# The tail of the attention: output weight and operands loaded in the last turn, 16 rows left behind the last sums, X reloaded last, products of the third group moved ahead

## The edit

Each quarter of the output weight is loaded by a DMA of its own from the last steps of turn 31 on, into the space of XAL as its last queries are done. Three chunks of the operands of groups 0, 1 and 2 are loaded in the draining turn. Of the last chunk, 112 rows are loaded once the 31st store has landed, and the last 16 rows after the 32nd, from ACT's queue, which also makes that store. X comes in four loads on SP's queue, group 1 in the draining turn, the others behind the reload of the last terms, between the weight pieces and operands. The three early chunks of group 1 are summed in banks 0 to 3 and added to X at once, which frees the banks for those of group 2; the last chunk of group 1 is then a sum of its own in banks 4 to 7. The order after the last rows is group 0, 2, 1, 3.

```diff
--- before.py
+++ after.py
@@ -30,8 +30,7 @@
 RAW_AT = NT * D
 HH_AT = RAW_AT + 2 * D + CW + 2 * NI * CW + 2 * DC * GW
 WD_AT = HH_AT + 2 * GW
-OUT_AT = RAW_AT + 2 * D + CW + 3 * CW
-OUT2_AT = OUT_AT + NI * CW
+OUT_AT = RAW_AT + 2 * D + CW + (NI + 3) * CW
 TC = 8
 TS = TOK // TC
 H = 128
@@ -161,14 +160,11 @@
         early.close()
         late = ExitStack()
         sbuf(late, "l_skip", [P, OUT_AT], F32)
-        WO = tuple(sbuf(late, f"WO{e}", [P, DC * D], F32R) for e in range(2))
-        ot = [tuple(sbuf(late, f"OT{g}{e}", [P, DC, GW], F32R) for e in range(2)) for g in range(2)]
+        OT3 = tuple(sbuf(late, f"OT3{e}", [P, DC, GW], F32R) for e in range(2))
         late.close()
-        late = ExitStack()
-        sbuf(late, "l_skip2", [P, OUT2_AT], F32)
-        ot.append((XTH, XTL))
-        ot.append(tuple(sbuf(late, f"OT3{e}", [P, DC, GW], F32R) for e in range(2)))
-        late.close()
+        slices = [XAL[:, :, GW * n:GW * (n + 1)] for n in range(G)]
+        WO = tuple(slices[0:2])
+        ot = (tuple(slices[2:4]), tuple(XAH[:, n, :].rearrange("p (c n) -> p c n", c=DC) for n in (2, 3)), (XTH, XTL), OT3)
 
         b_x = X[:, 0:2 * GT, :].rearrange("p (a t) d -> p a t d", t=GT)
         b_kt = X2[:, 0, 0, :]
@@ -993,13 +989,28 @@
         craw_in = [sem(f"c_raw_in{n}") for n in range(2)]
         ctodo = [p for i in range(NI) for p in pieces(i)]
         AHEAD = DC - 1
-        o = dict((n, sem("o_" + n)) for n in ("terms_in", "recip", "sums", "quotients", "settled", "wo_in"))
+        o = dict((n, sem("o_" + n)) for n in ("terms_in", "recip", "sums", "quotients", "settled", "wo_in", "early",
+                                             "early_out"))
         ot_in = [sem(f"o_ot_in{g}") for g in range(G)]
 
-        def load_ot(sp, g, c0, c1, signal):
+        def load_wo(sp, e, c0, c1):
+            sp.dma_start(WO[e][:, c0:c1, :].bitcast(F32), wo_s[e, :, D * c0:D * c1].rearrange("p (c n) -> p c n", n=D)
+                         ).then_inc(o["wo_in"], 16)
+
+        def load_ot(sp, g, e):
+            sp.dma_start(ot[g][e][:, 0:AHEAD, :].bitcast(F32), att_n[e, 0:P * AHEAD, GW * g:GW * (g + 1)].rearrange(
+                "(c p) n -> p c n", p=P)).then_inc(ot_in[g], 16)
+
+        def load_last(eng, g, q0, q1):
+
+            eng.wait_ge(ot_in[g], 32)
             for e in range(2):
-                sp.dma_start(ot[g][e][:, c0:c1, :].bitcast(F32), att_n[e, P * c0:P * c1, GW * g:GW * (g + 1)].rearrange(
-                    "(c p) n -> p c n", p=P)).then_inc(signal, 16)
+                eng.dma_start(ot[g][e][q0:q1, AHEAD, :].bitcast(F32),
+                              att_n[e, P * AHEAD + q0:P * AHEAD + q1, GW * g:GW * (g + 1)]).then_inc(ot_in[g], 16)
+
+        def load_x(sp, g):
+            sp.dma_start(X[:, GT * g:GT * (g + 1), :], x_mid[GT * g:GT * (g + 1)].rearrange("t p d -> p t d")
+                         ).then_inc(cx_in[g], 16)
 
         def from_turn(i, first):
             return not isinstance(i, int) or first <= i <= TURNS
@@ -1131,13 +1142,19 @@
                 wait_unit(sp, m["neg_max"], i, k, 2, 1, 1)
                 sp.dma_start(X1[KROW:KROW + 1, (k - 2) % G, :, :].bitcast(F32), NM[:, k % 2, :].bitcast(F32)
                              ).then_inc(row_in[k % 2], 16)
+            if isinstance(i, int) and i == TURNS - 1 and k >= 5:
+                sp.wait_ge(m["q_ps"], UNITS - 3 + k // 7)
+                n = k - 5
+                load_wo(sp, n // 2, n % 2 * 2, n % 2 * 2 + 2)
+            if tail(i, k, 0):
+                sp.wait_ge(m["q_ps"], UNITS - 1)
+                load_wo(sp, 1, 2, 4)
+                sp.wait_ge(o["settled"], 16 * (AHEAD * 32 // 4))
+                load_ot(sp, 0, 0)
             if tail(i, k, 1):
                 sp.wait_ge(m["q_ps"], UNITS)
-                for e in range(2):
-                    sp.dma_start(WO[e][:, :].bitcast(F32), wo_s[e]).then_inc(o["wo_in"], 16)
-                sp.wait_ge(o["settled"], 16 * (AHEAD * 32 // 4))
-                for g in range(2):
-                    load_ot(sp, g, 0, AHEAD, ot_in[g])
+                for g, e in ((0, 1), (1, 0), (1, 1)):
+                    load_ot(sp, g, e)
             if k == 4 and from_turn(i, 2):
                 store_settled(sp, i)
             if k == 6 and from_turn(i, 1):
@@ -1147,6 +1164,11 @@
                 p6, t6 = (i * 2 + (k - 6) // G), (k - 6) % G - 1
                 sp.dma_start(att[2 * t6:2 * t6 + 4, bass.ds(p6 * 2, 2)].rearrange("c h d e n -> c (h d e) n"),
                              OSB[:, t6 // 2, :]).then_inc(sums_out[t6 // 2], 16)
+            if tail(i, k, 3):
+                sp.wait_ge(m["vst"], UNITS * 2)
+                for e in range(2):
+                    load_ot(sp, 2, e)
+                load_x(sp, 1)
 
         def pool_step(pool, i, k):
             if active(i, k, 2) and k % 2 == 1:
@@ -1199,29 +1221,20 @@
             pool.wait_ge(m["wr_high"], n + 1)
             nc.gpsimd.tensor_tensor(WRL[:, w, :], WRAW[:, w, :], WRH[:, w, :], ALU.subtract).then_inc(m["wr_low"], 1)
 
-        def out_bank(g, t):
-
-            return bank(t if g % 2 else 4 + t)
-
-        def out_part(g, t, c):
-            return split_products(nc, out_bank(g, t), ot[g][0][:, c, P * t:P * (t + 1)], ot[g][1][:, c, P * t:P * (t + 1)],
-                                  rows_of(WO[0], c), rows_of(WO[1], c), c == 0, c == DC - 1)
-
-        def out_early(pe, g):
-
-            pe.wait_ge(o["wo_in"], 32)
-            pe.wait_ge(ot_in[g], 32)
-            pe.wait_ge(*((m["exps"], 2 * UNITS) if g else (m["maxed"], 4 * UNITS)))
-            pe.wait_ge(m["q_low"], UNITS)
-            for t in range(GT):
-                if t == GT - 1 and g == 0:
-                    break
+        EARLY_BANK, LAST_BANK = (4, 0, 0, 0), (4, 4, 0, 0)
+
+        def out_part(g, t, c, at, first, last):
+            return split_products(nc, bank(at + t), ot[g][0][:, c, P * t:P * (t + 1)], ot[g][1][:, c, P * t:P * (t + 1)],
+                                  WO[0][:, c, :], WO[1][:, c, :], first, last)
+
+        def out_early(pe, g, ts):
+            for t in ts:
+                if g == 2:
+                    pe.wait_ge(o["early_out"], t + 1)
                 for c in range(AHEAD):
-                    out_part(g, t, c)
-            if g == 1:
-                pe.wait_ge(m["pv_out"], UNITS // 2)
-                for c in range(AHEAD):
-                    out_part(0, GT - 1, c)
+                    last = out_part(g, t, c, EARLY_BANK[g], c == 0, g == 1 and c == AHEAD - 1)
+                if g == 1:
+                    last.then_inc(o["early"], 1)
 
         def pe_step(pe, i, k):
             tg, w = k % G, k // G
@@ -1298,9 +1311,19 @@
                         last = nc.tensor.matmul(both, K2[:, ks], X2[:, t3, :, qs], start=False, stop=True)
                     last.then_inc(m["scores"], 1)
             if tail(i, k, 3):
-                out_early(pe, 0)
+                pe.wait_ge(o["wo_in"], 64)
+                pe.wait_ge(ot_in[0], 32)
+                pe.wait_ge(m["maxed"], 4 * UNITS)
+                pe.wait_ge(m["q_low"], UNITS)
+                out_early(pe, 0, range(GT - 1))
             if tail(i, k, 4):
-                out_early(pe, 1)
+                pe.wait_ge(ot_in[1], 32)
+                pe.wait_ge(m["exps"], 2 * UNITS)
+                out_early(pe, 1, range(GT))
+                pe.wait_ge(m["pv_out"], UNITS // 2)
+                out_early(pe, 0, range(GT - 1, GT))
+                pe.wait_ge(ot_in[2], 32)
+                out_early(pe, 2, range(GT))
 
         def act_step(act, i, k):
             tg = k % G
@@ -1366,15 +1389,22 @@
                 nc.vector.tensor_tensor(X2[0:ROPE, tg, 1, :], QR[ROPE:P, :], X1[0:ROPE, tg, 1, :],
                                         ALU.subtract).then_inc(m["q_low"], 1)
 
+        LAST = P - 16
+
         def out_sync(sp):
-            load_pieces(sp, sc, ctodo, craw_in, 0, 2)
-            store_settled(sp, TURNS + 1)
-            sp.wait_ge(o["settled"], 16 * TURNS)
-            for g in range(2):
-                sp.wait_ge(ot_in[g], 32)
-                load_ot(sp, g, AHEAD, DC, ot_in[g])
-            for g in range(2, G):
-                load_ot(sp, g, 0, DC, ot_in[g])
+            sp.wait_ge(o["settled"], 16 * (TURNS - 1))
+            load_last(sp, 0, 0, LAST)
+            load_last(sp, 2, 0, LAST)
+            sp.wait_ge(m["p_low"], 2 * UNITS)
+            load_x(sp, 0)
+            load_pieces(sp, sc, ctodo, craw_in, 0, 1)
+            load_last(sp, 1, 0, LAST)
+            load_x(sp, 2)
+            load_pieces(sp, sc, ctodo, craw_in, 1, 2)
+            for e in range(2):
+                load_ot(sp, 3, e)
+            load_x(sp, 3)
+            load_last(sp, 3, 0, LAST)
             load_pieces(sp, sc, ctodo, craw_in, 2, None)
             for g in range(G - 1):
                 sp.wait_ge(sc["residual"], NT + GT * (g + 1))
@@ -1389,7 +1419,7 @@
             divide_terms(pool, TURNS + 1)
             low_terms(pool, TURNS + 1)
```

(67 more changed lines are left out.)

## The computation

```python
    out = jnp.einsum('bhqk,bkhd->bqhd', attn, v_c)
    out = out.reshape(b, s, N_HEADS * HEAD_DIM)
    return out @ Wo
...
    gate_up = jnp.einsum('bsh,oh->bso', x, w_gate_up)
    d = gate_up.shape[-1] // 2
    h = jax.nn.silu(gate_up[..., :d]) * gate_up[..., d:]
    return jnp.einsum('bsi,hi->bsh', h, w_down)
...
    x = x + _L1_attn_ref(_layernorm(x, axis=-1), ...)
    x = x + 0.5 * _L1_ffn_ref(_layernorm(x, axis=-1), L1_ffn_w_gate_up, L1_ffn_w_down)
```

## Baseline

| what | value |
|---|---|
| measured, median of 3 (lowest to highest) | 2717.61 us (2717.07 to 2718.01) |
| the profiled execution | 2718.16 us, span 2716.4 us |
| PE busy over the span | 2634.3 us, 97% |
| PE busy from 2290 to 2300 / from 2300 to 2309 us | 0.00 us / 0.00 us |
| granted clock there | 0.69 / 0.50 |
| DMA from 2279 to 2290 us | share 0.85, 303 GB/s |
| X<-x_mid, 4 issues of 1024 KB on ACT's queue | 10.2 us to landing (median) |
| WO<-wo_s, 2 issues of 1024 KB, from 2257.77 us | 5.9 us to landing (median) |

### One profiled run, no edit

How to read it: one execution, slowest core, us unless ns; L and a number is a source line. 1 busy time by engine, 2 the same in 40 slices (tenths; PEclk the granted TensorE clock), 3 DMA queues, 4 the chain that set the end, 5 groups by cost and what they waited for, 6 DMA issues and landing times.

```text
span 2716.4 us, 54299 instructions
## 1 busy us (share of the span) xinstructions
PE 2634.3 (97%) x16052; PEld 2138.6 (79%) x16052; DVE 1572.8 (58%) x2757; ACT 1610.6 (59%) x1984; POOL 1647.0 (61%) x1452
## 2 busy tenths in 40 slices
PE   7999999988999999999999999999999995999999
PEld 5878888865788888888888888888888884788887
DVE  7772223165677777777777777777777772322222
ACT  3331222155888888888888888888888883121221
POOL 2442000011899999999999999999999985610000
PEclk9999999998999999999999999999999998999999
DMA  3212000045333433333433333333334336510000
GB/s 136 58 52 72 16 15 7 9 157 178 87 87 96 101 88 97 97 88 95 100 93 97 95 93 96 94 95 97 88 96 101 88 94 203 165 33 0 15 16 16
DMA packets 121160, 224.93 MB, mean 83 GB/s; under 512 B 23441, under 2 KB 50065, under 8 KB 120466
## 3 DMA queue, kind: packets, MB, share of 16 engines
q1 hardware_dynamic: 118994, 220.04, 29.9%
q10 hardware_dynamic: 2112, 4.19, 0.4%
HBM read 103.55 MB, written 52.43 MB: 57 GB/s over the span
## 4 chain that ended last, share of the span: by engine, by line
PE 73%; DMA 2%; ACT 1%; POOL 1%; DVE 1%; issue 1%; SPq 0%; ACTq 0%; POOLq 0%; DVEq 0%
PE psum L54 14%; PE psum L55 13%; PE psum L56 13%; PE psum L1235 9%; PE psum L1298 9%; PE psum L1297 9%; PE psum L1270 5%; PE psum L1279 1%; POOL PL L1158 1%; DMA exq<-X 1%; DMA XTL<-att_n 0%; DMA att<-OSB 0%; DMA b_xn<-att 0%; PE psum L360 0%; PE psum L942 0%
## 5 line engine op out<-in xcount | busy, mean ns | idle before, releaser
L1158 POOL TENSOR_TENSOR PL<-PB,PH 128x1024 f16<-128x1024 f32 x512 | 1088.5, 2145 | 80.5 <-ACT PH L1316 80.4
L1336 DVE TENSOR_REDUCE MXS<-psum 128x2 f32<-128x512 f32 x1024 | 656.8, 682 | 32.2 <-PE psum L1235 6.1
L1316 ACT CAST PH<-PB 128x1024 f16<-128x1024 f32 x512 | 535.9, 1047 | 44.0
L1312 ACT ACTIVATE PB<-psum 128x1024 f32<-128x1024 f32 x512 | 523.0, 1021 | 10.9 <-POOL PL L1158 2.6
L54 PE MATMUL psum<-XAH,WRH 128*128 128x512 f32 x1024 | 412.5, 403 | 1.0 <-ACT VA L903 0.7
L1298 PE MATMUL psum<-X,K 128*128 128x512 f32 x1024 | 407.8, 398 | 0.0
L1297 PE MATMUL psum<-X,K 89*128 89x512 f32 x1024 | 406.2, 397 | 1.6 <-DVE NM L1355 1.6
L55 PE MATMUL psum<-XAH,WRL 128*128 128x512 f32 x1024 | 403.8, 394 | 0.0
L56 PE MATMUL psum<-XAL,WRH 128*128 128x512 f32 x1024 | 403.5, 394 | 0.0
L495 ACT ACTIVATE SG<-psum 128x512 f32<-128x512 f32 x88 | 52.6, 598 | 515.4 <-PE psum L56 515.4
L1235 PE MATMUL psum<-K,X 72*128 72x256 f32 x2048 | 348.9, 293 | 3.9 <-ACT X L1326 3.8
(11 more groups left out here) (135 smaller groups left out, 4143.5 us busy)
## 6 DMA issues: line engine op xcount, KB each, us to landing
X<-X SPq DMA_DIRECT2D x256, 256.0 KB, 3.3
RAW<-in_ffw SPq DMA_DIRECT2D x44, 384.0 KB, 3.1
WRAW<-in_wrope SPq DMA_DIRECT2D x64, 256.0 KB, 3.4
att<-OSB SPq DMA_DIRECT2D x128, 128.0 KB
b_xn<-att SPq DMA_DIRECT2D x32, 512.0 KB, 5.1
exq<-X SPq DMA_DIRECT2D x16, 512.0 KB, 4.2
exk<-X SPq DMA_DIRECT2D x16, 512.0 KB, 3.8
K<-exk SPq DMA_DIRECT2D x256, 32.0 KB
```

Of the source, the lines that this page charges most:

```text
L1158: nc.gpsimd.tensor_tensor(PL[:, k % G, half_at], PB[:, b, :], PH[:, k % G, half_at], ALU.subtract).then_inc(m["p_low"], 1)
L1312: nc.scalar.activation(PB[:, b, :], ST[b], ACT.Exp, scale=SC).then_inc(m["exps"], 1)
L1316: nc.scalar.copy(PH[:, slot, 1024 * b:1024 * (b + 1)], PB[:, b, :]).then_inc(m["p_high"], 1)
L1336: nc.vector.tensor_reduce(MXS[:, (k - 1) % 2, 2 * j:2 * j + 2], MX[j % 2].rearrange("p (q n) -> p q n", q=2), AXX, ALU.max).then_inc(m["ma ...
```

## On the chip

Change in run time: -0.48%.

| | before | changed |
|---|---|---|
| median (lowest to highest), same call | 2717.97 us (2717.07 to 2719.92) | 2705.06 us (2702.79 to 2710.29) |
| ratio to before, 95% interval | | 0.9952 (0.9942 to 0.9963) |
| span of the profiled execution | 2716.4 us | 2705.0 us |

The kernel became 12.9 us faster by the medians (2717.97 - 2705.06), which is clear of the interval. The forecast was 21 us, and the time lies outside its range.

What follows compares the result with a forecast made beforehand. A chain, not TensorE, was taken as the bound: last sums' store, terms' reload, TensorE idle 19.36 us. Terms 3.2 + 9.7 + 8.3 + 0.7 = 21.9 us, taken as 21, gave 2696.5 us, range 2690 to 2704.

Steps and rivals of the forecast that it cites:

- First term: Ahead of the first output products: weight and first operands arrive before TensorE asks, so 3.20 us of "issue" go.
- Second term: Last sums' store and terms' reload: with X fetched behind them they take 3 and 5.1 us, 9.7 us less.
- Third term: After the last quotients' store: only 16 rows per group left, on their own queue; no gain counted, 6 MB under way.
- Fourth term: 36 of the third group's 48 products move into the wait, 8.3 us; its operand's 0.7 us wait also goes.
- The strongest way to a slower kernel: Small fetches and quotients' store queue behind 6 MB, 16 us; late weight pieces delay the feed-forward 8 more; 2720 us.

## Afterwards

### Why the prediction was wrong

The forecast was a gain of 21 us, to 2696.5 (2690 to 2704). The kernel got 12.9 us faster, from 2717.97 to 2705.06 us (ratio 0.9952, interval 0.9942 to 0.9963). The direction was right; two costs that the change itself brings were put near nothing in the sum. The account below is of the stretch between a sums' product near 2240 and the first feed-forward product: 104.2 us before, 91.4 in the changed kernel, 92.1 in a second profiled execution of it.

**The main cause of the gain** is 36 output products of the third group of rows, moved into a wait of TensorE. With them put back behind the last rows, the stretch took 99.7 us, and the kernel 2713.8 us, the one of these experiments that is clear of the noise in the kernel's time (ratio to the kernel before 0.9968 to 0.9987). That is 8.3 of the 12.8 us that the profile shows (7.6 against the second execution), and the forecast for them was 8.3.

**First term: output weight and operands loaded earlier, forecast 3.2 us; the last sums came 1.1 us earlier.** The 3.20 us wait before the first early products did go. This is the first step that failed: the added loads in the last turn were put at "some tenths". They share SyncE's queue with the last units' own operands, whose 256 KB loads took 6.3 us to land instead of 3.0. In the changed kernel TensorE stands still for 2.79 us at 2252, while the DMA engines are busy for 0.99 of the time, and then runs at half clock until 2271 (granted clock 0.50; before 1.00 through 2262). With three of the four weight loads left out, the last sums' product came 3.6 us earlier and the stretch took 86.9 us, 4.5 less. With the same loads issued in the draining turn, the stall at 2252 was gone as well, but the stretch still took 90.4 us: TensorE waited 3.08 us for GpSimd and 0.75 us ahead of the early products. So by the profile 4.5 us go to fetching three quarters of the weight in this stretch, and only 1 to 1.7 of them to the place among the last units' transfers.

**Second term: X fetched behind the store of the last sums and the reload of the terms, forecast 9.7 us.** The store of the last sums and the reload of the terms fell from 9.35 and 8.43 us to 4.11 and 4.75, and the way from the last sums' product to the store of the last quotients by 8.9 us (7.4 in the second execution). As a local reading the term was right. As a gain of the kernel it was not, which is the second failure of the sum: it took the transfers behind as unchanged. With X put back to its early place that way got 8.7 us longer but the stretch only 2.1, since the last 16 rows were then there 2.3 us after the store instead of 5.8 and the products with them began at full clock. Three of X's 4 MB are moved from one set of critical transfers onto the next.

**Third term: the store of the last quotients and the fetch behind it, of 16 rows a group, forecast no gain and no loss.** Here 6.1 us were lost. The store itself took 7.64 us where it took 2.15, and the way from there to the first product with the last rows 5.8 instead of 5.2. The 6 MB under way were named in the forecast, but not charged to the store. With these loads held back until it had landed, the store took 2.19 us, which shows the cause. The stretch got 3.2 us longer all the same, as TensorE then waited 6.84 us for the operands of group 3; the median of 2710.2 us points the same way, within the noise. A page of the Trainium skill, "DMA: Bandwidth & Descriptors", section "Issuing engines are not separate DMA queues", says that transfers started from different engines run on the same 16 DMA engines and interleave there. The traces agree: a queue of its own did not keep the store short (7.64 us beside the loads, 2.19 without them).

**Fourth term: the products moved ahead, forecast 8.3 us, and 0.7 us for the third group's operand.** The way from the first product with the last rows to the feed-forward fell from 35.3 to 26.4 us, 8.9 us. This term held.

**Sum.** 1.1 + 8.9 - 5.5 - 0.6 + 8.9 = 12.8 us, and 12.9 by the medians. Behind the first feed-forward product both profiled executions take 372.0 us, as forecast. Five of the seven executions of the changed kernel and its variants take 370.4 or 370.5 us there, so a difference of 1.6 us in that part is variation.

**The strongest way to a slower kernel** was said to be that these small fetches and the store queue behind the whole 6 MB, 16 us more. They don't wait for the whole of it: the cost was 6.1 us. By the Trainium skill, page "DMA: Bandwidth & Descriptors", section "Queues, rings and completion order", a DMA engine goes round between the queues with work, packet by packet. That fits a store that is stretched to 3.6 times (7.64 / 2.15) and not held until 6 MB have passed.

What stays open: how the 4.5 us for the weight split into the delay of single small transfers and the slow clock behind it, as no run kept the clock up all the way with the loads in place. In the run that held the loads behind the store, the clock was back at 1.00 from 2262 to 2268 and the last sums' product came no earlier (37.2 us into the stretch, 37.0 in the changed kernel), so the slow clock behind 2262 cost little. No run fetched all 128 rows of the last chunk again, so what it is worth to leave 16 is not shown. Parts of the stretch differ by up to 1.4 us between two executions of one kernel, so attributions under about 1.5 us are not firm. The experiments other than the one on the third group are told apart from the changed kernel by the profile alone.

### What to carry to other kernels

When a bulk transfer is moved out of the way of one critical transfer, list the critical ones that it now runs beside, and charge each with it: here 8.9 us won on two transfers came with 6.1 lost on the next ones. A queue of its own did not shield the small transfer here (7.64 us beside the loads, 2.19 without). In a stretch where the DMA engines are full for much of the time (0.99 to 1.06 in many windows here), changing the order of the loads moved its end by 1 to 3 us, while work given to the idle TensorE was won nearly in full (7.6 to 8.3 us). A prefetch into the last turns of a pipelined loop shares its queue with the loop's own small loads; price it by a run without it.

### What the runs showed of the hardware

- After a stop of 2.79 us the granted clock fell to 0.50 and stayed there until 2271, though TensorE had work again from 2255 on (6.89 of 7.00 us busy in the first window). The time at 0.50 differed widely: behind stops of 2.05 to 3.29 us at the same place it was between 3 and 17 us, 3 behind the shortest and 7 behind the longest. In the kernel before, two shorter waits at 2254 and 2257 (1.02 and 0.60 us) left the clock at 1.00, and those of 3.07 and 3.20 us were followed by 3 to 4 us at 0.50.
- Small transfers beside a full load: the 256 KB store took 2.15 and 2.19 us with little beside it, and 7.10 to 8.36 us in every run where SyncE's loads were under way. The first late product came 5.7 to 6.6 us after that store where only 16 rows were left and the loads went on, and 2.3 us where X was already in.
